# Regrouping VectorE's, ScalarE's and GpSimd's passes in a quantized gated FFN

**Trace summary.** One profiled execution on the slowest core, in us unless ns is written; L12 is line 12 of the kernel. 1 busy time (PEld: TensorE's weight loads), 2 busy tenths in 40 slices (PEclk: granted clock), 3 DMA queues, 4 the chain that ended last, 5 costly groups with the idle time before them and its releaser, 6 DMA issues. The chain is left out here.

```text
span 990.2 us, 12959 instructions
## 1 busy us (share of the span) xinstructions
PE 816.3 (82%) x4747; PEld 530.0 (54%) x4747; DVE 725.7 (73%) x910; ACT 480.7 (49%) x679; POOL 615.7 (62%) x374
## 2 busy tenths in 40 slices
PE   2679989999999979999997999998979489910178
PEld 1456555555665545665554565564644368700178
DVE  4464866985777797677679787989873664799976
ACT  5334455644355555445455554444344153964650
POOL 3528786876878686787886675986978100335600
PEclk9779999999999999999999999999999689965589
DMA  7010000001000000100000002000100000000001
GB/s 257 24 52 12 23 1 22 12 11 54 12 17 6 22 1 23 44 21 12 12 19 4 22 7 80 12 12 11 43 1 1 0 1 1 1 0 0 0 22 65
DMA packets 19389, 23.18 MB, mean 23 GB/s; under 512 B 3584, under 2 KB 13952, under 8 KB 19328
## 3 DMA queue, kind: packets, MB, share of 16 engines
q1 hardware_dynamic: 19328, 22.36, 7.8%
HBM read 11.87 MB, written 2.10 MB: 14 GB/s over the span
## 5 line engine op out<-in xcount | busy, mean ns | idle before, releaser
L664 DVE TENSOR_REDUCE mx<-ring 128x2 f32<-128x1024 f32 x192 | 229.3, 1222 | 117.5 <-PE ring L421 116.9
L823 POOL TENSOR_TENSOR acc<-acc,prob 128x1024 f32<-128x1024 f32 x96 | 230.7, 2403 | 20.4 <-ACT prob L526 8.1
L526 ACT ACTIVATE prob<-ring 128x1024 f32<-128x1024 f32 x128 | 127.7, 1026 | 131.3 <-PE ring L442 130.9
L454 PE MATMUL O<-prob,vals 128*64 128x512 f32 x512 | 119.6, 598 | 0.0
L823 POOL TENSOR_TENSOR acc<-acc,xs 128x1024 f32<-128x1024 f32 x48 | 114.9, 2394 | 7.2 <-POOL acc L823 2.7
L442 PE MATMUL ring<-qh,kh 64*128 64x512 f32 x384 | 91.3, 470 | 12.7 <-DVE mx L664 8.8
L421 PE MATMUL ring<-kh,qh 64*128 64x512 f32 x384 | 79.8, 436 | 23.8 <-DVE kh L656 18.4
L808 POOL TENSOR_TENSOR kcos<-kcos,rot 128x512 f32<-128x512 f32 x32 | 42.9, 1342 | 72.5 <-DVE kh L656 72.5
L442 PEld LDWEIGHTS ring<-qh,kh 64*128 64x128 f32 x384 | 36.8, 187 | 81.7 <-issue 38.9
L805 POOL TENSOR_TENSOR rot<-rot,cs 128x512 f32<-128x512 f32 x32 | 43.0, 1344 | 58.0 <-DMA rot<-kraw 58.0
L442 PE MATMUL ring<-qh,kl 64*128 64x512 f32 x384 | 77.7, 399 | 0.0
(11 more groups left out here) (235 smaller groups left out, 1992.4 us busy)
## 6 DMA issues: line engine op xcount, KB each, us to landing
rot<-kraw SPq DMA_DIRECT2D x128, 64.0 KB, 2.0
toks<-in_ctx SPq DMA_DIRECT2D x8, 512.0 KB, 4.6
out<-xs SPq DMA_DIRECT2D x8, 256.0 KB, 2.1
xs<-in_x SPq DMA_DIRECT2D x1, 1536.0 KB, 14.0
vals<-in_L_xattn_Wkv SPq DMA_DIRECT2D x2, 512.0 KB, 7.3
toks<-in_L_ffn_w_gate SPq DMA_DIRECT2D x1, 768.0 KB, 5.0
toks<-in_L_ffn_w_up SPq DMA_DIRECT2D x1, 768.0 KB, 6.5
cs<-in_L_ffn_w_down SPq DMA_DIRECT2D x1, 768.0 KB, 4.4
```

Source lines behind the costliest of these rows:

```text
L454: mm = pe.matmul(O[64 * h:64 * h + 64, :], vals[p // 2][:, kt, p % 2 * 128 + 64 * h:][:, 0:64], prob[t % NP][:, h * 512:(h + 1) * 512], st ...
L526: nc.scalar.activation(prob[t % NP], ring[TURN["T", n, kt] % 3][:, :], ACT.Exp).then_inc(exp_done, 1)
L664: dve.tensor_reduce(mx[:, :, qt, c], M[:, :].rearrange("p (h k) -> p h k", h=2), AX.X, ALU.max).then_inc(max_done, 1)
L823: pool.tensor_tensor(acc[:, :], acc[:, :], prob[t % NP], ALU.add).then_inc(add_done, 2 if kt == KT - 2 else 1)
```

**Old kernel.**

| | us |
|---|---|
| median of 3 runs | 991.69 (989.35 to 991.92) |
| the profiled execution's own time | 992.02 |
| its span | 990.2 |
| gates' scale ready | at 840.99 |
| last maximum of gate times sigmoid ends | at 906.2 |
| scale of these products ready | at 918.1 |
| last maximum of the last products ends | at 944.5 |
| VectorE, 128x2048: tensor_scalar undisturbed | 1.23 |
| VectorE, 128x2048: two-tensor product undisturbed | 2.29 |
| VectorE, 128x2048: maximum | 2.27 |
| ScalarE, 128x2048: one pass | 2.0 |
| TensorE idle before the gates' first matmul | 3.79 |
| TensorE, one job of six matmuls at full granted clock | 1.3 |

**Computes.**

```python
def act_qdq(x):
    qmax = 2.0 ** (ACT_BITS - 1) - 1.0
    scale = jnp.maximum(jnp.max(jnp.abs(x)) / qmax, 1e-12)
    return jnp.clip(jnp.round(x / scale), -qmax - 1.0, qmax) * scale

def fixed_qdq_u16(x):
    scale = 1.0 / 65536.0
    return jnp.clip(jnp.round(x / scale), 0.0, 65535.0) * scale
...
x = act_qdq(x)                                   # 2048 tokens x 256, layer norm done
up = act_qdq(x @ lpbq_dequant(w_up).T)           # 2048 x 768
gate = act_qdq(x @ lpbq_dequant(w_gate).T)       # 2048 x 768
sig = fixed_qdq_u16(jax.nn.sigmoid(gate))
gate = act_qdq(gate * sig)
o = act_qdq(gate * up)
return o @ lpbq_dequant(w_down).T
```

**Modification.** The gates' maximum is fetched by TensorE after the first up job instead of the fourth. Nine matmuls whose results nobody reads stand before the gate jobs. ScalarE copies out four up blocks' chunks less before the first sigmoid and rounds the gates of block 5 as well. VectorE's rounds are reordered: the sigmoid's integers of a block, which release GpSimd's product, now stand just ahead of two maxima, and GpSimd multiplies block 4 too. The up maxima are one reduction for each block instead of four. ScalarE does the scaled addition of all ups; VectorE subtracts for blocks 0 to 3, GpSimd for 4 and 5. Of the last products VectorE takes blocks 0 to 3 and GpSimd 4 and 5, and all six maxima stand at the end.

```diff
--- before.py
+++ after.py
@@ -936,10 +936,10 @@
         Y_, GATE, UP, GS, OO = range(5)
 
 
-        ACT_GATES, POOL_PRODUCTS, POOL_UPS, ACT_UPS, POOL_LAST = (1, 2, 4), (0, 1, 2, 3), (5, 1, 3), (4,), (5, 4, 3)
-        DVE_UPS = (0, 2)
-        ROUND_UPS = (5, 1, 3, 4)
-        LAST = (5, 1, 4, 2, 3)
+
+        ACT_GATES, POOL_PRODUCTS = (1, 2, 4, 5), (0, 1, 2, 3, 4)
+        ROUND_UPS, POOL_UPS, DVE_UPS = (4, 5, 0, 1, 2, 3), (4, 5), (0, 1, 2, 3)
+        ROUND_LAST, POOL_LAST = (1, 2, 3, 4, 5), (4, 5)
 
         block = st.enter_context(nc.Block())
 
@@ -979,6 +979,9 @@
                     mm = pe.transpose(o[:, t * 128:(t + 1) * 128], Y[:, (4 * c + t) * D + kt * 128:][:, 0:128], ident[:, :])
                 mm.then_inc(job_ready, 1)
             largest(Y_)
+            for k in YT_J[-6:]:
+                pe.wait_ge(full[bank_of(k)], turn_of(k) + 1)
+            whole(9)
             for k in GU_J:
                 o = free(k)
                 _, g, ot, n = k
@@ -988,7 +991,7 @@
                     mm = pe.matmul(o[:, :], a[:, (kt * 2 + g) * FF + ot * 128:][:, 0:128],
                                    c[:, kt * TOK + n * 512:][:, 0:512], start=i == 0, stop=i == len(steps) - 1)
                 mm.then_inc(job_ready, 1)
-                if k == ("GU", 1, 0, 3):
+                if k == ("GU", 1, 0, 0):
                     largest(GATE)
             largest(UP)
             largest(GS)
@@ -1037,12 +1040,10 @@
             gates, ups = GU_J[:len(GU_J) // 2], GU_J[len(GU_J) // 2:]
             for k in gates:
                 evacuate(k)
+            for k in ups[0:4]:
+                evacuate(k)
             act.wait_ge(sc_done, GATE + 1)
-            for o in range(2):
-                if o in ACT_GATES:
-                    rounded(G[:, o * TOK:(o + 1) * TOK], rs[:, GATE:GATE + 1]).then_inc(gm_done, 1)
-                for k in ups[4 * o:4 * o + 4]:
-                    evacuate(k)
+            rounded(G[:, TOK:2 * TOK], rs[:, GATE:GATE + 1]).then_inc(gm_done, 1)
             for o in range(OT):
                 act.wait_ge(gq_done, o + 1)
                 if o >= 2:
@@ -1053,7 +1054,7 @@
                     rounded(G[:, (o + 2) * TOK:(o + 3) * TOK], rs[:, GATE:GATE + 1]).then_inc(gm_done, 1)
                 act.wait_ge(sig_done, o + 1)
                 rounded(yt[o % 2][:, :], 65536.0).then_inc(sm_done, 1)
-                for k in ups[4 * o + 8:4 * o + 12]:
+                for k in ups[4 * o + 4:4 * o + 8]:
                     evacuate(k)
             act.wait_ge(sc_done, UP + 1)
             for o in ROUND_UPS:
@@ -1062,11 +1063,8 @@
 
                 return nc.scalar.activation(v, v, ACT.Identity, bias=magic[:, 1:2])
 
-            for o in ACT_UPS:
-                act.wait_ge(uq_done, ROUND_UPS.index(o) + 1)
-                integers(U[:, o * TOK:(o + 1) * TOK]).then_inc(ua_done, 1)
             act.wait_ge(sc_done, GS + 1)
-            for n, o in enumerate(LAST):
+            for n, o in enumerate(ROUND_LAST):
                 g = G[:, o * TOK:(o + 1) * TOK]
                 rounded(g, rs[:, GS:GS + 1]).then_inc(gsm_done, 1)
                 if o in POOL_LAST:
@@ -1101,10 +1099,7 @@
             for n, o in enumerate(POOL_LAST):
                 g = G[:, o * TOK:(o + 1) * TOK]
                 pool.wait_ge(gsi_done, n + 1)
-                if o in ACT_UPS:
-                    pool.wait_ge(ua_done, ACT_UPS.index(o) + 1)
-                else:
-                    pool.wait_ge(ui_done, POOL_UPS.index(o) + 1)
+                pool.wait_ge(ui_done, POOL_UPS.index(o) + 1)
                 pool.tensor_tensor(g, g, U[:, o * TOK:(o + 1) * TOK], ALU.mult).then_inc(og_done, 1)
 
         @block.vector
@@ -1187,39 +1182,44 @@
             scale(GATE, part[:, 1, :], sc[:, Y_:Y_ + 1])
             ups = list(GU_J[half:])
 
-            def gate_product(o):
-
+            def gate_integers(o):
                 g = G[:, o * TOK:(o + 1) * TOK]
-                sg = yt[o % 2][:, :]
-                dve.wait_ge(sm_done, o + 1)
-                dve.tensor_scalar(sg, sg, MAGIC + 65535.0, MAGIC, ALU.min, ALU.subtract).then_inc(sq_done, 1)
-                if o not in POOL_PRODUCTS:
-                    dve.wait_ge(sq_done, o + 1)
-                    dve.tensor_tensor(g, g, sg, ALU.mult).then_inc(gs_done[o % 2], 1)
-
-            def product_max(o):
-                dve.wait_ge(gs_done[o % 2], o // 2 + 1)
-                return dve.tensor_reduce(part[:, 3, o:o + 1], G[:, o * TOK:(o + 1) * TOK], AX.X, ALU.max, apply_absolute_value=True)
-
-            for o in range(OT):
-                g = G[:, o * TOK:(o + 1) * TOK]
-
                 if o in ACT_GATES:
                     dve.wait_ge(gm_done, ACT_GATES.index(o) + 1)
                 else:
                     link(dve.tensor_scalar(g, g, rs[:, GATE:GATE + 1], MAGIC, ALU.mult, ALU.add))
                 dve.tensor_scalar(g, g, MAGIC, None, ALU.subtract).then_inc(gq_done, 1)
+
+            def sigmoid_integers(o):
+                sg = yt[o % 2][:, :]
+                dve.wait_ge(sm_done, o + 1)
+                dve.tensor_scalar(sg, sg, MAGIC + 65535.0, MAGIC, ALU.min, ALU.subtract).then_inc(sq_done, 1)
+
+            def up_max(o):
                 for k in ups[4 * o:4 * o + 4]:
-                    ins = chunk_max(k)
-                if o == OT - 1:
+                    dve.wait_ge(full[bank_of(k)], turn_of(k) + 1)
+                return dve.tensor_reduce(part[:, 2, o:o + 1], U[:, o * TOK:(o + 1) * TOK], AX.X, ALU.max, apply_absolute_value=True)
+
+            def product_max(o):
+                dve.wait_ge(gs_done[o % 2], o // 2 + 1)
+                return dve.tensor_reduce(part[:, 3, o:o + 1], G[:, o * TOK:(o + 1) * TOK], AX.X, ALU.max, apply_absolute_value=True)
+
+
+            gate_integers(0)
+            up_max(0)
+            for o in range(OT - 1):
+                gate_integers(o + 1)
+                sigmoid_integers(o)
+                ins = up_max(o + 1)
+                if o == OT - 2:
                     link(ins)
-                    scale(UP, part[:, 2, :], sc[:, Y_:Y_ + 1], (lambda: gate_product(OT - 2), lambda: product_max(OT - 3)))
-                else:
-                    if o >= 1:
-                        gate_product(o - 1)
-                    if o >= 2:
-                        product_max(o - 2)
-            gate_product(OT - 1)
+                    scale(UP, part[:, 2, 0:OT], sc[:, Y_:Y_ + 1], (lambda: product_max(OT - 3),))
+                elif o:
+                    product_max(o - 1)
+            sigmoid_integers(OT - 1)
+            dve.wait_ge(sq_done, OT)
+            last = G[:, (OT - 1) * TOK:OT * TOK]
+            dve.tensor_tensor(last, last, yt[(OT - 1) % 2][:, :], ALU.mult).then_inc(gs_done[(OT - 1) % 2], 1)
             product_max(OT - 2)
             link(product_max(OT - 1))
 
@@ -1227,21 +1227,22 @@
 
             def up_integers(o):
                 u = U[:, o * TOK:(o + 1) * TOK]
-                link(dve.tensor_scalar(u, u, rs[:, UP:UP + 1], MAGIC, ALU.mult, ALU.add))
+                dve.wait_ge(uq_done, ROUND_UPS.index(o) + 1)
                 link(dve.tensor_scalar(u, u, MAGIC, None, ALU.subtract))
 
-            scale(GS, part[:, 3, 0:OT], tmp[:, 3:4], tuple(lambda o=o: up_integers(o) for o in DVE_UPS))
+            scale(GS, part[:, 3, 0:OT], tmp[:, 3:4], (lambda: up_integers(0), lambda: up_integers(1)))
             link(dve.tensor_scalar(G[:, 0:TOK], G[:, 0:TOK], rs[:, GS:GS + 1], MAGIC, ALU.mult, ALU.add))
-            for o in (0, 1, 2):
+            for o in DVE_UPS:
                 g, u = G[:, o * TOK:(o + 1) * TOK], U[:, o * TOK:(o + 1) * TOK]
-                if o in POOL_UPS:
-                    dve.wait_ge(ui_done, POOL_UPS.index(o) + 1)
-                if o in LAST:
-                    dve.wait_ge(gsm_done, LAST.index(o) + 1)
-                link(dve.scalar_tensor_tensor(g, g, MAGIC, u, ALU.subtract, ALU.mult))
-                dve.tensor_reduce(part[:, 4, o:o + 1], g, AX.X, ALU.max, apply_absolute_value=True)
-            for n, o in enumerate(POOL_LAST):
-                dve.wait_ge(og_done, n + 1)
+                if o >= 2:
+                    up_integers(o)
+                if o in ROUND_LAST:
+                    dve.wait_ge(gsm_done, ROUND_LAST.index(o) + 1)
+                ins = dve.scalar_tensor_tensor(g, g, MAGIC, u, ALU.subtract, ALU.mult)
+            link(ins)
+            for o in range(OT):
+                if o in POOL_LAST:
+                    dve.wait_ge(og_done, POOL_LAST.index(o) + 1)
                 ins = dve.tensor_reduce(part[:, 4, o:o + 1], G[:, o * TOK:(o + 1) * TOK], AX.X, ALU.max, apply_absolute_value=True)
             link(ins)
             link(dve.tensor_scalar(tmp[:, 3:4], sc[:, GS:GS + 1], sc[:, UP:UP + 1], None, ALU.mult))
```

More of the change, by code:

```diff
@@ L916, in build_ffn @@
         gsm_done, gsi_done, og_done = sem("gsm_done"), sem("gsi_done"), sem("og_done")
-        ui_done, ua_done = sem("ui_done"), sem("ua_done")
+        ui_done = sem("ui_done")
```

**Effect.** Faster: a run takes 1.3% less time than it did.

The changed kernel takes 978.54 us (median of 4 runs, 973.97 to 979.48) where the kernel before takes 990.9 (median of 4, 989.35 to 991.92). The ratio is 0.9865, with a 95% interval of 0.9845 to 0.9886; the quotient of the two medians is 0.9875. The profiled execution took 978.11 us, its span is 975.9 us.

The account below looks back on a forecast made before the run. The prediction took VectorE to set the end of the gated stage. Its terms, 11.8 + 4.8 - 3.8 = 12.8 us, were taken as 12.4, for about 979.3 us, range 975.5 to 984.5.

Parts of the forecast that it names:

- First step: Gates' scale: with one up job instead of four ahead of VectorE's transpose, the scale comes about 3.7 us earlier.
- The nine matmuls: Before the gates: they fit into TensorE's gap of 3.79 us and give back at most half a microsecond.
- Second step: Rounds: two reductions hide each GpSimd product; last product maximum ends 11.8 us earlier (894.4, not 906.2), First step included.
- Third step: Products' scale: VectorE does two integer passes, not four; the stretch shrinks from 11.9 to about 7.1 us, 4.8 gained.
- Fourth step: Last products: VectorE gets a fourth product and two integer passes; stretch grows from 26.3 to about 30 us, 3.8 given back.
- The way to a slower kernel: Rounds: TensorE drops to half clock, up jobs take 2.6 us not 1.3, ScalarE waits; 996 us; slower given 0.03.

**Why the prediction was right, and which step of it was not.**

**The time.** Forecast were 979.3 us (975.5 to 984.5) and a faster kernel; measured were 978.54 us after 990.9. The stretch from the feed-forward part's first layer norm pass to the last maxima is 12.73 us shorter; the forecast's sum was 12.8, of which it took 12.4.

**The main cause** is the new order in the rounds over the six blocks, VectorE's and ScalarE's together: the up maxima are ready 8.06 us earlier, two thirds of the gain. With VectorE's order alone undone (the sigmoid's integers, which release GpSimd's product, again behind the up maximum) that is lost entirely: the up maxima come 8.14 us later and the kernel takes 986.75 us.

Two parts make it up, and a run shows each. The first is the length of the rounds. From the release of the first GpSimd product to the up maxima it takes 35.80 us before and 31.15 in the changed kernel; with VectorE's new order put alone into the kernel before it takes 31.41, so 4.39 of the 4.65 us are the order's. The other 0.26 us are not put down to any edit. The reason can be seen in the passes: with the order undone three tensor_scalar passes meet a GpSimd product and take 3.58, 3.66 and 3.55 us, while in the changed kernel, where two reductions cover most of each product, such passes take 1.25 to 1.5 us, apart from the first, which has one reduction ahead of it and takes 2.79. The second part is the start of the rounds. The first product is released 65.76 us after the first layer norm pass instead of 69.17, because ScalarE leaves four copies until after the first sigmoid; with the copies in the old order it is back at 69.62 us, of which 0.38 were there before that edit could act, and the rounds behind it are as short as in the changed kernel (31.08 us). This part needs the first: with VectorE's order undone VectorE waits for exactly those late copies ahead of the release, which comes 4.2 us later.

The forecast held that VectorE sets the end, and walked its list through. In the changed kernel the chain of work that ended last runs along ScalarE, from 839.3 to 872.4 us, and only from there along VectorE, which is busy without a pause itself from 851.15: the two pace these rounds together.

The Trainium skill, page "SBUF — State Buffer", section "Who interferes with whom", states that a tensor_scalar in a two-port mode and a GpSimd operation exclude each other for a whole instruction, while a reduction never takes the shared ports on this chip. The runs agree: with VectorE's order undone a pass issued 2.03 us behind the start of a product ended 1.08 us behind its end, having taken 3.66 us, while a reduction beside a product kept its 2.28 us.

**First step: the gates' scale, 3.7 us earlier, as a gain.** Wrong in its content. The forecast put this gain down to VectorE's wait of 3.83 us for the transpose, which sat behind four up jobs. The scale does come 3.41 us earlier, but that is worth nothing: fetched after the fourth up job again, the kernel takes 978.42 us and the last maxima are even 0.45 us earlier, since the fetch in the middle holds TensorE up and delays the fourth up job's copy by 1.70 us. What did put the first sigmoid 3.40 us ahead (58.62 us after the first layer norm pass against 62.02) is that ScalarE leaves the copies of the second up block until after it. With the copies in the old order, and the scale early, the sigmoid is back at 62.1 us and the kernel takes 981.0 us. The forecast named the copies only as what keeps ScalarE ahead and gave the 3.7 us to the scale. It was right in size by luck, put down to the wrong edit: the wait that ended last ahead of the sigmoid was for the up jobs that ScalarE had to copy first, the fourth in the changed kernel and the eighth in the old order of the copies.

**The nine matmuls: at most half a microsecond back.** Right. Without them the kernel took 979.22 us, and its last maxima come at the same 145.74 us after the first layer norm pass. They do keep the granted clock at 1.00, where the gates' first 5 us have 0.57 without them. That makes the third gate job 0.7 us earlier, but the fourth starts at 18.72 us with them and 18.71 without: VectorE, which makes the matmuls' operands, sets that pace.

**Second step: the last product maximum 11.8 us earlier.** The forecast let two reductions hide each GpSimd product, took off three stalls of 2.3 us and moved the fifth product to GpSimd. Measured 10.77: 8.06 up to the up maxima and 2.71 from there, where the fifth product has gone to GpSimd. The term was 1.0 us too large. The traces show two things that the forecast does not name: a wait of 0.68 us of VectorE for the ups' maximum from TensorE, and stalls that the two reductions were to hide and did not, 2.79, 1.49 and 1.48 us for passes of 1.2 to 1.3. How much of the 1.0 us each is stays open, since the forecast's walk through the new order is not written down and ScalarE paces these rounds as well. The 2.71 us are read from the traces and were not tried alone: the fifth product (2.29 us) and the sigmoid's integers of the same block (1.22) have left this stretch, and the wait of 0.68 has come into it.

**Third step: the products' scale, 4.8 us gained.** Measured 5.86, from 11.68 to 5.82 us. The forecast was that VectorE does two integer passes there, not four, and that the first waits for GpSimd's second subtraction. Both hold; mis-sized is the wait. It was taken from a pass of 4.50 us, and the pass took 3.22: issued at 894.21 us, it met the second of GpSimd's two subtractions (887.95 to 896.35) half done and ended 1.08 us behind it. The term was 1.06 us too small.

**Fourth step: the last products, 3.8 us given back.** Measured 3.90, from 26.65 to 30.55 us. The mechanism was right: VectorE's fourth product was expected to run into GpSimd's and wait about as one of 4.67 us had. Its size was not: it took 6.49 us, having been issued 0.29 us after GpSimd's. With 4.67 in its place the stretch would be 28.7 us (an estimate: 30.55 - 1.82), where about 30 were forecast, so an error of over a microsecond in the other direction, which the forecast doesn't let one find, made the term come out right. That it fits within 0.1 us is luck. With the ups and last products shared out as before both stretches return (11.68 and 26.66 us), and the third and fourth steps together are worth 1.93 us. The kernel then took 979.27 us.

**The sum.** The two misses of a microsecond, 1.0 too much in the second step and 1.06 too little in the third, cancelled. That the sum of 12.8 us meets the measured 12.73 is therefore luck in part; the range, 975.5 to 984.5 us, would have held either of them.

**The way to a slower kernel**, TensorE at half clock holding ScalarE up, did not come: the granted clock stayed at 1.00 from 840 to 870 us and was 0.83 from 870 to 880. TensorE was idle for 2.19 us with full banks, and ScalarE's chain did not wait for it.

**What to carry to other kernels.**

When two engines exclude each other for whole instructions, place the release of the other's work directly ahead of instructions that do not clash with it, and as many of them as it lasts: two reductions of 2.3 us for a product of 4.6. A wait that a change shortens is a gain only if nothing else ends at the same time; here a scale that was ready 3.4 us sooner was worth nothing, and four copies moved behind a sigmoid were worth 3.4 us. Where a change has parts that need each other, undoing one shows what it and all that hangs on it are worth together (8.14 us here), and adding it alone shows its own share (4.32 us); it takes both runs to tell. Terms of 1 to 2 us in 980 are read from distances between events in the traces, which agreed within 0.1 us where the code was the same, apart from 0.4 us in one trace, and not from medians of a few runs: single runs of one kernel lay up to 5.5 us apart.

**What the runs showed of the hardware.**

- Of two instructions that clash, the one that comes first runs at its own length. With VectorE's order undone in the changed kernel, a gate pass issued at 855.26 us took 1.22 us, and GpSimd's product, begun 0.16 us later, 5.54 instead of 4.65; later in that trace, where the product came first, the pass took 3.66 us and the product 4.61.
- A waiting VectorE pass got in between GpSimd operations that follow each other without a recorded pause: in the kernel before, a pass issued at 906.71 us ended at 909.93, in the middle of GpSimd's three from 900.45 to 913.39. Here the pass waited out one operation, not the row of them. Issued just behind the start of one (0.29 us, in the changed kernel) it waited nearly all of it: VectorE's product, 2.29 us undisturbed, took 6.49 and ended at 916.74, in the middle of GpSimd's two from 909.96 to 921.11.
- Matmuls of 512 columns follow each other every 0.43 us at a granted clock of 0.50 (1.2 GHz) and every 0.23 us at 1.00 (2.4 GHz), both in the trace without the nine matmuls. In that trace TensorE had no matmul from 794.98 to 798.77 us, and the granted clock was 1.00 until 796 and 0.50 from 797 to 803; with nine matmuls in that gap it stayed at 1.00. That gave nothing here. Without them TensorE fell 0.7 us behind in its first two jobs (2.70 and 2.25 us); then the clock was back, a job took 1.4 us, and the operands came only every 2.13 us.
